# Seven half tiles and a tile table made on the VectorE in a mixture-of-experts kernel

### Which function is being tuned?

```python
x = x + gnn(layernorm(x), adj, W, a)        # x (32, 256, 128), adj (32, 256, 256)
x = x + ffn(layernorm(x), ...)

def ffn(x, Wg, bg, W1, b1, W2, b2):          # E = 8, H = 512, TOP_K = 2
    xf = x.reshape(-1, D)
    top_w, top_i = top_k(xf @ Wg + bg, TOP_K)
    top_w = softmax(top_w, axis=-1)
    w_dense = sum(one_hot(top_i, E) * top_w[..., None], axis=1)
    out = zeros_like(xf)
    for e in range(E):
        h = gelu(xf @ W1[e] + b1[e])
        out = out + w_dense[:, e:e+1] * (h @ W2[e] + b2[e])
```

### What was edited?

The last seven slots become half tiles of 256 rows (`quarters` gives 2 blocks of 128 rows in place of 4); the first 32 keep 512. Every loop over blocks and every width follows. The weights of a half slot are copied as before. The tables, which took small matmuls on TensorE between steps on DVE, are now made by DVE alone, replicated over partitions, each step waiting for the one before by a semaphore. The second table counts whole and odd tiles of each expert, pairs what does not fill the 16 later whole slots into halves, and is made in eleven parts, one ahead of each of the first eleven slots on DVE. The core of the diff; the remaining steps of the tables are of the kinds shown:

```diff
@@ -28,10 +28,14 @@
 HC = D + 2
 W = 512
 Q = W // P
-SLOTS = TOK * K // W + E - 1
+HALF = W // 2
 GA = 24
 NA = 16
-NB = SLOTS - NA
+NP = TOK * K // W - NA
+NS = E - 1
+SLOTS = NA + NP + NS
+NJ = NP + (NS + 1) // 2
+CUTS = TOK // W
 E1 = E + 1
 PAD_ROWS = (E - 1) * W
 STRIDE = TOK + W
...
@@ -245,6 +264,14 @@
                 for q in range(n):
                     experts[i + q] = values[q]
 
+        def quarters(i):
+
+            return Q if i < NA + NP else HALF // P
+
+        def scattered(i):
+
+            return 16 * sum(quarters(k) for k in range(i % RING, i + 1, RING))
+
...
                 if i >= RING:
                     sp.wait_ge(s["xt_ps"], i - RING + 1)
                     sp.wait_ge(s["row_gates"], i - RING + 1)
-                sp.dma_start(xt[:, b, :, :], xs[bass.ds(r, W), :].rearrange("(p q) r -> p q r", q=Q)
+                sp.dma_start(xt[:, b, 0:n, :], xs[bass.ds(r, n * P), :].rearrange("(p q) r -> p q r", q=n)
                              ).then_inc(tile_in[b], 16)
 
             experts = {}
             for j in range(SLOTS):
...
                 b = i % RING
                 ready(pe, "xt_normed", i)
                 freed(pe, "xt_lo", i)
-                for q in range(Q):
+                for q in range(quarters(i)):
                     m = nc.tensor.transpose(bank[i % 2][:, q * P:(q + 1) * P], xt[:, b, q, 0:D], ident[:])
                 m.then_inc(s["xt_ps"], 1)
 
             def up(i):
-                b = i % 2
+                b, n = i % 2, quarters(i) * P
                 ready(pe, "xt_lo", i)
                 pe.wait_ge(w1_in[b], i // 2 * 16 + 16)
                 for c in range(C):
                     hi, lo = [W1now[:, b, k, c * P:(c + 1) * P] for k in range(2)]
                     freed(pe, "gelu_done", i * C + c, C)
-                    nc.tensor.matmul(U[c][:], hi, xTh[:, b, :], start=True, stop=False)
-                    nc.tensor.matmul(U[c][:], hi, xTl[:, b, :], start=False, stop=False)
-                    nc.tensor.matmul(U[c][:], lo, xTh[:, b, :], start=False, stop=True).then_inc(s["up_ps"], 1)
+                    nc.tensor.matmul(U[c][:, 0:n], hi, xTh[:, b, 0:n], start=True, stop=False)
+                    nc.tensor.matmul(U[c][:, 0:n], hi, xTl[:, b, 0:n], start=False, stop=False)
+                    nc.tensor.matmul(U[c][:, 0:n], lo, xTh[:, b, 0:n], start=False, stop=True).then_inc(s["up_ps"], 1)
...
-                if j == 0:
-                    pe.wait_ge(s["base_ready"], G)
-                    table_counts(1).then_inc(s["ntile_ps"], 1)
-                if j == 1:
-                    table_ends(1).then_inc(s["ends_ps"], 1)
-                if j == 2:
-                    table_sums(1).then_inc(s["sums_ps"], 1)
-                if j == 3:
-                    pe.wait_ge(s["tab_ready"], 6)
...
             def gelu(i, e):
+                n = quarters(i) * P
                 for c in range(C):
                     ready(act, "up_ps", i * C + c)
                     if c % 2 == 0:
                         freed(act, "g_lo", i * 2 + c // 2)
-                    nc.scalar.activation(g_sb[:, c, :], U[c][:], ACT.Gelu, bias=bT[:, bass.ds(e * C + c, 1)]
+                    nc.scalar.activation(g_sb[:, c, 0:n], U[c][:, 0:n], ACT.Gelu, bias=bT[:, bass.ds(e * C + c, 1)]
                                          ).then_inc(s["gelu_done"], 1)
 
+            def after(n):
+
+                dve.wait_ge(s["table_step"], n)
+
+            def count_cuts(out, n):
+
+                after(n)
+                dve.tensor_tensor(cut[:], counted[:].rearrange("p (e x) -> p e x", x=1).to_broadcast([P, E, CUTS]),
+                                  cuts[:].rearrange("p (x c) -> p x c", x=1).to_broadcast([P, E, CUTS]), ALU.is_gt
+                                  ).then_inc(s["table_step"], 1)
+                after(n + 1)
+                dve.tensor_reduce(out, cut[:], AX.X, ALU.add).then_inc(s["table_step"], 1)
+
+            def sum_before(out, of, n):
+
+                after(n)
+                dve.tensor_tensor(summed[:], before[:], of.rearrange("p (x e) -> p x e", x=1).to_broadcast([P, E1, E]),
+                                  ALU.mult).then_inc(s["table_step"], 1)
+                after(n + 1)
+                dve.tensor_reduce(out, summed[:], AX.X, ALU.add).then_inc(s["table_step"], 1)
+
...
+            def find_past(number, first, k, n):
+
+                after(n)
+                dve.tensor_tensor(past[:, 0:k, :], number.rearrange("p (j x) -> p j x", x=1).to_broadcast([P, k, E1]),
+                                  first.rearrange("p (x i) -> p x i", x=1).to_broadcast([P, k, E1]), ALU.is_ge
+                                  ).then_inc(s["table_step"], 1)
+                after(n + 1)
+                dve.tensor_reduce(passed[:, 0:k], past[:, 0:k, :], AX.X, ALU.add).then_inc(s["table_step"], 1)
+
...
+            def first_table(part):
+
+                if part == 0:
+                    dve.wait_ge(s["base_ready"], GA)
+                    dve.scalar_tensor_tensor(out=counted[:], in0=base[:], scalar=float(W - 1), in1=base0[:],
+                                             op0=ALU.subtract, op1=ALU.subtract).then_inc(s["table_step"], 1)
+                    count_cuts(left[:], 1)
+                if part == 1:
+                    sum_before(begun[:], left[:], 3)
+                    find_offset(stride9[:], 5)
+                    find_jump(6)
+                if part == 2:
+                    find_past(tile_no[:, 0:NA], begun[:], NA, 7)
+                    find_expert(eid_all[:, 0:NA], NA, 9)
+                    sum_jumps(pair[:, 0, 0:NA], NA, 10)
+                if part == 3:
+                    after(12)
+                    dve.tensor_copy(eid_i[:, 0:NA], eid_all[0:1, 0:NA]).then_inc(s["tab_ready"], 1)
+                    dve.tensor_tensor(row_i[:, 0:NA], pair[0:1, 0, 0:NA], tile_row[0:1, 0:NA], ALU.add
+                                      ).then_inc(s["tab_ready"], 1)
+                    dve.tensor_scalar(done_to[:], begun[:], float(NA), None, ALU.min).then_inc(s["table_step"], 1)
+                    after(13)
+                    dve.tensor_tensor(done9[:, 0:E], done_to[:, 1:E1], done_to[:, 0:E], ALU.subtract
+                                      ).then_inc(s["table_step"], 1)
+
+            def close_counts():
+
+                dve.wait_ge(s["base_ready"], G)
+                dve.tensor_copy(base_i[:], base[0:1, :]).then_inc(s["ends_ready"], 1)
+
+            def second_table(part):
+
+                if part == 0:
+                    after(14)
+                    dve.scalar_tensor_tensor(out=counted[:], in0=base[:], scalar=float(HALF), in1=base0[:],
+                                             op0=ALU.subtract, op1=ALU.subtract).then_inc(s["table_step"], 1)
+                    count_cuts(whole[:, 0:E], 15)
+                    after(17)
+                    dve.tensor_tensor(counted[:], base[:], base0[:], ALU.subtract).then_inc(s["table_step"], 1)
+                    count_cuts(begun_any[:], 18)
...
+                if part == 3:
+                    find_offset(starts[:], 28)
+                    find_jump(29)
+                    find_past(tile_no[:], begun[:], NJ, 30)
+                if part == 4:
+                    find_expert(pair[:, 1, :], NJ, 32)
+                    sum_jumps(passed[:], NJ, 33)
+                    after(35)
+                    dve.tensor_tensor(pair[:, 0, :], passed[:], tile_row[:], ALU.add).then_inc(s["table_step"], 1)
...
+                if part == 10:
+                    after(54)
+                    dve.tensor_copy(eid_all[:, NA + NP:SLOTS], picked[:, 1, :]).then_inc(s["table_step"], 1)
+                    dve.tensor_copy(row_i[:, NA + NP:SLOTS], picked[0:1, 0, :]).then_inc(s["tab_ready"], 1)
+                    after(55)
+                    dve.tensor_copy(eid_i[:, NA:SLOTS], eid_all[0:1, NA:SLOTS]).then_inc(s["tab_ready"], 1)
...
                 if i - GA in range(6, 10):
-                    TABLE_DVE[i - GA - 6](0)
+                    first_table(i - GA - 6)
...
-            table_begin(1)
+            close_counts()
...
-                if 1 <= j <= 3:
-                    TABLE_DVE[j](1)
+                if j < 11:
+                    second_table(j)
                 if on(j, 0, SLOTS):
                     x_low(j)
                 if on(j, 2, SLOTS):
```

### What does the profiler show before the change?

How to read it: one execution, slowest core, us unless ns; L and a number is a source line. 1 busy time by engine, 2 the same in 40 slices (tenths; PEclk the granted TensorE clock), 3 DMA queues, 4 the chain that set the end, 5 groups by cost and what they waited for, 6 DMA issues and landing times.

```text
span 503.6 us, 9482 instructions
## 1 busy us (share of the span) xinstructions
PE 407.7 (81%) x2320; PEld 336.9 (67%) x2320; DVE 387.8 (77%) x1408; ACT 342.4 (68%) x737; POOL 341.2 (68%) x346
## 2 busy tenths in 40 slices
PE   1787899999999834899999999999999999992000
PEld 1566777887888633688888888888888888871000
DVE  3378988988988861778888888888888888880491
ACT  1477788788787715688888888888888888840000
POOL 3265577777777777877777777777777777777000
PEclk9999899999999965899999999999999999997555
DMA  7662244454437928398887667766666676520799
GB/s 230 217 169 63 74 139 125 144 145 130 139 120 144 160 96 317 128 303 304 294 292 251 244 245 252 252 237 239 236 244 247 247 247 224 196 85 1 292 402 305
DMA packets 66886, 102.98 MB, mean 204 GB/s; under 512 B 9111, under 2 KB 45637, under 8 KB 65808
## 3 DMA queue, kind: packets, MB, share of 16 engines
q1 hardware_dynamic: 33392, 37.99, 26.4%
q10 hardware_dynamic: 24352, 47.19, 25.2%
q0 software_dynamic: 9088, 17.20, 11.0%
HBM read 35.96 MB, written 27.32 MB: 126 GB/s over the span
## 4 chain that ended last, share of the span: by engine, by line
POOL 39%; issue 29%; PE 10%; DVE 7%; DMA 6%; ACT 5%; POOLq 1%; ACTq 1%; SPq 1%; DVEq 0%
POOL expert_out L447 26%; POOL routed_rows L431 13%; DMA W2hl<-expert_out 4%; PE bank L497 3%; PE bank L519 3%; PE bank L510 2%; ACT relu_sb L713 2%; DMA X<-in_x_dram 2%; DVE relu_sb L931 1%; ACT pT L729 1%; ACT h_sb L704 1%; DVE nmax L938 1%; PE bank L537 1%; PE bank L487 1%; POOLq L447 1%
## 5 line engine op out<-in xcount | busy, mean ns | idle before, releaser
L447 POOL DMA_INDIRECT expert_out<-Wstage,out_row x156 | 185.6, 1190 | 54.3 <-issue 54.3
L431 POOL DMA_INDIRECT routed_rows<-X,slot x128 | 126.2, 986 | 38.9 <-issue 37.4
L790 ACT ACTIVATE Wstage<-bank,bT 128x512 f32<-128x512 f32 x156 | 105.2, 687 | 3.0 <-PE bank L618 2.3
L1180 DVE TENSOR_TENSOR gTl<-Wstage,gTh 128x1024 fp32r<-128x1024 f32 x78 | 95.6, 1225 | 2.7
L1178 DVE CAST gTh<-Wstage 128x1024 fp32r<-128x1024 f32 x78 | 61.0, 782 | 15.4 <-ACT Wstage L790 15.3
L775 ACT ACTIVATE Wstage<-Wstage 128x128 f32<-128x128 f32 x156 | 64.0, 483 | 6.5 <-DMA Wstage<-routed_rows 6.4
L616 PE MATMUL bank<-xTh,W1now 128*128 128x512 f32 x156 | 66.3, 425 | 0.0
L635 PE MATMUL bank<-gTh,W2now 128*128 128x512 f32 x156 | 64.9, 416 | 0.0
L618 PE MATMUL bank<-xTh,W1now 128*128 128x512 f32 x156 | 63.0, 404 | 0.0
L617 PE MATMUL bank<-xTl,W1now 128*128 128x512 f32 x156 | 62.6, 401 | 0.0
L637 PE MATMUL bank<-gTh,W2now 128*128 128x512 f32 x156 | 61.5, 394 | 0.0
(11 more groups left out here) (161 smaller groups left out, 812.4 us busy)
## 6 DMA issues: line engine op xcount, KB each, us to landing
W1now<-W1hl ACTq DMA_DIRECT2D x37, 512.0 KB
W2now<-W2hl ACTq DMA_DIRECT2D x37, 512.0 KB, 3.5
Wstage<-routed_rows SPq DMA_DIRECT2D x39, 268.0 KB, 3.1
adj_sb<-in_adj_dram SPq DMA_DIRECT2D x32, 256.0 KB
Wstage<-in_L_ffn_W_dram ACTq DMA_DIRECT2D x16, 256.0 KB, 4.1
W1hl<-expert_out SPq DMA_DIRECT2D x4, 1024.0 KB, 7.8
W2hl<-expert_out SPq DMA_DIRECT2D x4, 1024.0 KB, 16.2
out_dram<-X ACTq DMA_DIRECT2D x8, 512.0 KB, 7.2
```

The costliest lines, as they stand in the source:

```text
L431: pool.indirect_dma_start(xs, bass.IndirectOffsetOnAxis(ap=slot[:, n, k:k + 1], axis=0), X[:, n, :], None).then_inc(rows_sent[0 if g < GA ...
L447: pool.indirect_dma_start(ytok, bass.IndirectOffsetOnAxis(ap=out_row[:, b, q:q + 1], axis=0), ys[:, i % YRING, q, :], None, bounds_check=S ...
L790: nc.scalar.activation(g_sb[:, c, :], U[c][:], ACT.Gelu, bias=bT[:, bass.ds(e * C + c, 1)]).then_inc(s["gelu_done"], 1)
L1180: dve.tensor_tensor(gTl[:, b, c, :], g_sb[:, c, :], gTh[:, b, c, :].bitcast(F32), ALU.subtract).then_inc(s["g_lo"], 1)
```

### What were the times without the change?

| what | value |
|---|---|
| median of three runs | 504.88 us (503.91 to 504.92) |
| profiled execution, time / span | 505.37 / 503.6 us |
| busy in the span: TensorE, DVE, ACT, GpSimd | 407.7, 387.8, 342.4, 341.2 us |
| granted TensorE clock, mean | 0.925 |

### What was expected?

The prediction took TensorE, without gaps at 6.42 us a slot, to bound the expert stage. 504.9 less 14 (half slots) less 5 (drain) plus 3 (delayed operands) gave 489 us, range 481 to 497.

### Did it help?

The edit saved 5.4% of the run time.

The changed kernel takes 478.14 us (478.00 to 478.59, three runs) against 504.88 us: a ratio of 0.9462, with a 95% interval of 0.9433 to 0.9491. The profiled span went from 503.6 to 476.9 us.

A forecast was written before the change was run, and what follows sets the result against it.

The forecast's parts named there:

- their weight copies do not hold them up: Half slots: at full DMA share a half slot needs 3.5 us; copies holding them at 6.4 us was only the slower case.
- The half slots, 14 us: Seven half slots, all on the path: each gains 2.0 us, 14 us in all.
- the drain behind them, 5 us: Behind the last full matmul: two scatters and some wide calls less, 5 us gained.
- The 4.4 us: Time of a half slot: ACT's six wide and two narrow calls, about 4.3 us, plus a little for waits.
- GpSimd, said to keep pace but not to lead: Expert stage: four scatters a slot at 1.208 us each, waiting little more than the gap between issues.
- The tables, charged with 3 us: Second table's small DVE instructions, 0.75 us a slot, nearly fill DVE's slack of 0.8 us: 3 us lost to delayed operands.
- The slower case of the prediction, 511 us: Weight copies hold half slots at 6.4 us and the table stretches eleven slots by 0.8 us each; chance of slower 0.05.

### Why was the prediction wrong?

**The main cause.** The seven half tiles shorten two queues at once that ran at nearly the same pace, TensorE's products and GpSimd's scatters, and either queue alone, left as it was, would have kept most of the gain away. With the tables of the change and all 39 slots whole the kernel took 501.96 us. With half slots whose matmuls still ran over 512 columns it took 493.73 us, 8.2 us less. With half slots that still sent four scatters, two of them blank, it took 496.06 us, 5.9 us less. With both halved it is 478.14 us, 23.8 us less. After the change GpSimd's scatters set the end: from the 30th slot on it sends 26 of them at 1.335 us without waiting for an output, and 14 blank ones more made that stretch 17.7 us longer.

**What was right.** That the kernel gets faster, that TensorE is without a gap in the whole slots (6.42 us each), that the seven half slots are on the path, and that their weight copies do not hold them up: TensorE waited for none there.

**The half slots, 14 us, and the drain behind them, 5 us: too small by 5.9 us.** From the 30th slot's output to the last scatter the trace shows 62.15 us before and 37.24 us after, 24.9 us less where 19 were forecast. The step that failed is the half slot, put at 4.4 us against 6.42 for a whole one; TensorE's half slots started 3.45 us apart. The start of TensorE's last product divides the stretch: up to it 50.14 us became 29.49, 20.65 us less where 14 were forecast, and 7 times the missing 0.95 us are just that difference. From there to the last scatter 12.01 us became 7.75, 4.3 us less; the drain's 5 us, put without a working, were a little too much.

The 4.4 us came from a sum of the lengths of ACT's calls (4.3 us), 550 ns for each of the six wide ones, a figure taken between a call that normalises 128 columns (483 ns) and a GELU call over 512 (687 ns). The GELU call over 256 columns takes 476 ns, less than the other over 128, and the calls overlap: four of them span 1.57 us together, 0.39 us each. That ACT weighs in the half slots was not wrong: when a third of the products there was left out, TensorE's half slots still started 3.41 us apart, TensorE waited 0.64 to 1.19 us for ACT in each of four, and the time stayed at 477.61 us.

With a fourth pass in the half slots' products, which put TensorE's half slot at 4.26 us, close to the forecast, the stretch took 40.30 us. TensorE's last product then started 5.85 us later within the stretch, but the drain was 2.8 us shorter, as GpSimd had less left to send; so 3.1 of the 5.9 us come back with the slower pace. In the whole time of that run, 478.52 us, the 3.1 us did not stand out.

**GpSimd, said to keep pace but not to lead.** In whole slots that holds, but barely, and the rows of the kernel before had it: 143 scatters took 172.8 us with 50.3 us of gaps, so four took 6.24 of a slot's 6.42 us. That it waits for outputs there is inferred: in 13 of the 20 slots from the 10th to the 29th its first scatter starts 0.85 us after the weighing ends, behind a gap of 0.67 us in place of 0.30. In the half slots the statement fails. There TensorE needs 3.45 us and GpSimd 2.7, but GpSimd enters them behind: the first half slot's output was weighed by 416.62 us and its scatter began at 421.72 us, as the scatters of the whole slots before it were still in the queue. It does not catch up before the end, so the gain is counted in scatters not sent: 14 times 1.335 us is 18.7 us. The remaining 6.2 us of 24.9 are what the 40 scatters before took beyond that pace (59.6 us less 40 times 1.335), by the records some 4.6 us of longer scatters and 1.6 us of longer gaps.

The Trainium skill, page "GPSIMD Engine Reference", section "4. When to use GPSIMD", says that GpSimd's own cores generate the descriptors of a DMA issued through it. That fits the trace, which does not show the descriptors: a scatter of which no row is written still took GpSimd 0.98 us.

**The tables, charged with 3 us: the wrong sign.** The second table does fill DVE: in a run with the tables of the change and whole slots it was busy for 38.2 us of 40, against 34.5 before. But TensorE had no gap in those 40 us, before or after, so no operand came too late. Work that fits into an engine's slack was charged as if it did not. By its ratio that run was 2.6 us faster than before (1.4 to 3.7), and 2.0 us of the change's gain lie ahead of the 30th slot. Of these, 0.7 us is an earlier first output, which moves by up to 3.4 us from one execution to the next, and 1.3 us a shorter way from there to the 30th (186.36 us before, 185.05 after). Part of that is the whole slot's pace: with the new tables and whole slots it was 6.36 us between the weighings of the 13th and the 37th slot (295.32 to 447.96 us) against 6.40 before (295.78 to 449.32); why it is shorter, the runs do not tell.

Together: 5.9 us in the half slots and the drain, and 5.0 us between the 3 us charged and the 2.0 us gained, less 0.2 us behind the last scatter, are 10.7 of the 10.9 us by which the forecast of 489 us was above the 478.14 us measured; the rest is rounding. The slower case of the prediction, 511 us, is not the sum of its terms: eleven slots of 0.8 us more and no gain in the half slots make 513.7 us, or 508.7 with the drain's 5 us.

### What carries over to other kernels?

When two engines are near each other in a loop, here at 6.42 us a slot and 6.24 with gaps, shorten both or expect little: either alone gave 6 to 8 us, and both together 24. Take an engine's pace from the distance between starts in a timeline, not from a sum of mean lengths, and do not take a call's length from a call of another kind. Look at the engine that empties the last buffers: here its backlog, not the faster producer's pace, set the end. Small work on an engine with slack cost nothing here, as neither producer nor consumer showed a gap, so charge it only where such a gap can be named.

### What did the runs show of the hardware?

Matmuls over 256 columns start 0.12 us apart and those over 512 columns 0.23 us, at a granted clock of 1.00 (the 2.4 GHz level). The Trainium skill, page "TensorE: Matmul & The Clock Gate", section "Step-by-step: what each phase is for", gives a gap of one cycle for each column plus about 2.5 ns; an estimate from it is 216 ns for 512 columns and 109 ns for 256, and the trace is some 6 and 10% above them.

A scatter of 128 rows takes GpSimd 0.98 us at the least and 0.30 us to the next, whether its rows are written or all out of bounds. In the whole slots some take longer, up to 1.97 us; the longest are first scatters of a slot, 0.85 us after its output was weighed. In the run with half slots and matmuls over 512 columns such first scatters took 0.98 to 1.06 us; what stretches the others was not isolated.
